# Layer 0 of a fused four-layer graph network: probabilities of six tiles turned by DMA instead of TensorE

**Profiler page.** The page is one execution under the profiler, slowest core; times in us unless marked ns, Lnnn a source line. Parts: engine busy times, 40 slices in busy tenths (PEclk is TensorE's granted clock), DMA queues, the critical chain, the costliest instruction groups (busy, mean ns, idle before and its releaser), DMA issues.

```text
span 144.6 us, 3320 instructions; the slowest of 8 cores (142.5 to 144.6 us)
## 1 busy us (share of the span) xinstructions
PE 126.1 (87%) x1193; PEld 100.2 (69%) x1193; DVE 112.9 (78%) x344; ACT 99.4 (69%) x194; POOL 52.3 (36%) x75
## 2 busy tenths in 40 slices
PE   5859999899997998989997849999489789999690
PEld 5734557475864767959996749999374467777690
DVE  0774799899889899883889659999757589878860
ACT  3146388978878576899785299940836997887830
POOL 2588035799500000552375000002580275652000
PEclk9995999999999999999999999999879999999999
DMA  4889999998000000000000000000000000002011
GB/s 97 191 167 129 131 160 168 136 211 167 0 0 0 0 5 0 0 9 0 5 0 0 5 0 0 0 7 2 0 0 0 0 5 0 0 5 73 0 39 43
DMA packets 12194, 6.33 MB, mean 44 GB/s; under 512 B 8720, under 2 KB 10896, under 8 KB 12176
## 3 DMA queue, kind: packets, MB, share of 16 engines
q1 hardware_dynamic: 11024, 4.00, 15.7%
q0 software_dynamic: 1152, 2.10, 9.9%
HBM read 5.57 MB, written 0.52 MB: 42 GB/s over the span
## 4 chain that ended last, share of the span: by engine, by line
PE 52%; DVE 21%; issue 9%; ACT 8%; DMA 3%; POOL 2%; SPq 0%; DVEq 0%; POOLq 0%; ACTq 0%
PE turned L986 7%; PE scores L558 5%; PE scores L560 4%; PE scores L559 4%; PE out_ps L558 3%; DMA xs<-in_x 3%; PE out_ps L560 3%; PE out_ps L559 3%; DVE z L1517 3%; DVE stats L1313 2%; DVE scores L1437 2%; DVE weighed_late L1517 2%; ACT probs L1214 2%; PE scores L970 2%; PE scores L966 1%
## 5 line engine op out<-in xcount | busy, mean ns | idle before, releaser
L612 POOL TENSOR_TENSOR rstd<-var_eps,minus_half 128x4 f32<-128x4 f32 (+2 forms) x12 | 9.9, 829 | 46.8 <-DVE minus_mean L1320 46.7
L1580 DVE TENSOR_TENSOR pT<-turned,pT 128x512 f16<-128x512 f32 x32 | 20.5, 682 | 3.7 <-ACT pT L1230 3.6
L1230 ACT ACTIVATE pT<-turned 128x512 f16<-128x512 f32 x32 | 17.4, 597 | 3.9 <-PE turned L986 3.9
L558 PE MATMUL out_ps<-val_hi,pT 128*128 128x128 f16 x112 | 19.5, 219 | 0.5 <-DVE xs L1594 0.5
L560 PE MATMUL out_ps<-val_hi,pT 128*128 128x128 f16 x112 | 19.5, 219 | 0.0
L559 PE MATMUL out_ps<-val_lo,pT 128*128 128x128 f16 x112 | 19.5, 219 | 0.0
L986 PE MATMUL turned<-ident,probs 128*128 128x128 f32 x128 | 17.0, 275 | 2.7 <-ACT probs L1214 1.6
L1214 ACT ACTIVATE probs<-z,exp_bias 128x1024 f32<-128x1024 f32 x16 | 18.5, 1155 | 0.0
L986 PEld LDWEIGHTS turned<-ident,probs 128*128 128x128 f32 x128 | 14.1, 141 | 5.1 <-ACT probs L1214 4.1
L1080 ACT ACTIVATE hn<-xs,norm_bias,rstd 128x128 f32<-128x128 f32 x20 | 8.3, 483 | 12.3 <-POOL norm_bias L619 12.3
L697 POOL TENSOR_TENSOR z<-z,minus 128x1024 f32<-128x1024 f32 x5 | 10.7, 2134 | 11.6 <-ACT z L1191 11.6
(11 more groups left out here) (272 smaller groups left out, 330.3 us busy)
## 6 DMA issues: line engine op xcount, KB each, us to landing
code<-in_adj POOLq DMA_DIRECT2D x8, 256.0 KB, 9.2
xs<-in_x SPq DMA_DIRECT2D x2, 256.0 KB, 3.8
w_later<-in_later SPq DMA_DIRECT2D x1, 384.0 KB, 7.3
w_early<-in_early SPq DMA_DIRECT2D x1, 256.0 KB, 5.6
out_x<-xs SPq DMA_DIRECT2D x1, 256.0 KB, 2.3
w_early<-in_early SPq DMA_DIRECT2D x1, 195.5 KB, 5.9
codeT<-code SPq DMA_TRANSPOSE x8, 3.6
out_x<-xs SPq DMA_DIRECT2D x1, 128.0 KB, 1.8
```

Source lines behind the costliest of these rows:

```text
L558: nc.tensor.matmul(psum, lhs[0], rhs[0], start=start, stop=False)
L612: ins = nc.gpsimd.tensor_tensor(rstd[:, b:e], var_eps[:, b:e], minus_half[:, b:e], ALU.pow)
L1230: nc.scalar.activation(pT_hi[:, g % 2, 4 * hf:4 * hf + 4, :], turned[:, hf, :].rearrange("p (j i) -> p j i", i=P), ACT.Copy).then_inc(pT_h ...
L1580: nc.vector.tensor_tensor(pT_lo[:, g % 2, 4 * hf:4 * hf + 4, :], turned[:, hf, :].rearrange("p (j i) -> p j i", i=P), pT_hi[:, g % 2, 4 * ...
```

**Old kernel.**

| quantity | value |
|---|---|
| time, median of 3 runs | 146.84 us (145.89 to 147.79) |
| profiled execution | 146.44 us; span of its slowest core 144.6 us |
| PE busy | 126.1 us (87%) |
| DVE busy | 112.9 us (78%) |
| ACT busy | 99.4 us (69%) |
| POOL busy | 52.3 us (36%) |
| exp of a tile, 128x1024, on ACT | 1155 ns |
| eviction of the high part, 128x512, on ACT | 597 ns |
| subtraction for the low part, 128x512, on DVE | 682 ns |
| the chain that ended last | PE 52%, DVE 21%, issue 9%, ACT 8% |

**Task.**

```python
h = relu(layernorm(x)); x = x + L0(h, adj)   # attention whose score form depends on the edge's type
h = relu(layernorm(x)); x = x + L1(h, adj)   # mean over neighbours, two projections, leaky relu
h = relu(layernorm(x)); x = x + L2(h, adj)   # attention, scores s_i + s_j
h = relu(layernorm(x)); x = x + L3(h, adj)   # attention, scores h A h^T

def L0(h, adj):                              # the layer that the change touches
    src, dst, val = h @ qw.T + qb, h @ kw.T + kb, h @ vw.T + vb
    scores = einsum('bnd,det,bme->bnmt', src, a, dst)
    s = leaky_relu(scores[n, m, adj[n, m]], 0.2)
    return softmax(s, axis=-1) @ val @ pw.T + pb
```

**Change tried.** For tiles 0 to 5 of layer 0 the probabilities are no longer turned by TensorE. ScalarE copies the row-major probabilities (128x1024, fp32) to fp16 (`crossed_hi`), GpSimd subtracts this from them for the low part (`crossed_lo`), both in unused parts of src_hi and src_lo, and SyncE's queue issues one DMA transpose for each part straight into pT, which has three buffers instead of two. This `cross` of tile t stands in step t+1 between the two halves of tile t+1. The relu of a tile goes to a buffer of its own. Tiles 6 and 7 and layer 3 go as before. The eight DMA transposes of the adjacency follow on the same queue behind the twelve new ones. A line of "..." is a part left out.

```diff
@@ -28,6 +28,9 @@
 LIFTS = 4
 WEIGHED_ON_POOL = ()
 WITNESSED_EARLY = ((4, "A"), (4, "C"))
+CROSSED = (0, 1, 2, 3, 4, 5)
+TURNS = 3
+ROWS_KEPT = 4
 Z = 4
 HINTED_ON_PE = R - 4
 HINTED = ("degree", 0, 2)
...
@@ -113,6 +116,8 @@
         beside.setdefault((r + (r > 0), "C"), []).append(("minus", r))
     for r, at in enumerate(WITNESSED_EARLY if not all_types else ()):
         beside.setdefault(at, []).insert(0, ("witness", r))
+    for t in CROSSED if not all_types else ():
+        beside.setdefault((t + 1, "B"), []).insert(0, ("cross", t))
 
 
     g0, g1, g2 = GROUPS[1]
...
@@ -280,7 +285,7 @@
         z = sb("z", [P, Z, N], F32)
         weighed_late = sb("weighed_late", [P, R, HALF], F32)
         probs = sb("probs", [P, 2, N], F32)
-        pT = sb("pT", [P, 2, 2, R, P], F16)
+        pT = sb("pT", [P, TURNS, 2, R, P], F16)
         pT_hi, pT_lo = pT[:, :, 0], pT[:, :, 1]
         s_j = sb("s_j", [P, N], F32)
         hw_hi = sb("hw_hi", [P, R, D + 1], F16)
...
@@ -363,6 +368,16 @@
         def weighed(hf, j):
 
             return z[:, :, :].rearrange("p a (h n) -> p (a h) n", n=HALF)[:, j, :] if hf == 0 else weighed_late[:, j, :]
+
+        def crossed_rows(t):
+
+            return src_hi[:, FIRST + t % ROWS_KEPT, :], src_lo[:, FIRST + t % ROWS_KEPT, :]
+
+        def relu_half(g, hf, all_types):
+
+            if all_types:
+                return probs[:, g % 2, hf * HALF:(hf + 1) * HALF]
+            return src_lo[:, FIRST + ROWS_KEPT + hf, :].bitcast(F32)
 
         def lifted(n):
             return probs[:, :, :].rearrange("p a (h n) -> p (a h) n", n=HALF)[:, n % LIFTS, :]
...
@@ -581,7 +599,13 @@
                         sp.dma_start(w_early[:, FOLDED * D:], early[:, FOLDED * D:]).then_inc(w_rest_in, 16)
                         sp.dma_start(w_later[:, :, :], later).then_inc(w_later_in, 16)
 
-                        for r in range(R) if not all_types else ():
+                        for t in CROSSED:
+                            for part, (made, rows) in enumerate(zip((crossed_hi, crossed_lo), crossed_rows(t))):
+                                if t >= TURNS:
+                                    sp.wait_ge(out_ready, t - TURNS + 1)
+                                sp.wait_ge(made, t + 1)
+                                sp.dma_start_transpose(pT[:, t % TURNS, part], rows).then_inc(crossed_in[t], 16)
+                        for r in range(R):
                             sp.wait_ge(adj_in[r], 16)
                             sp.dma_start_transpose(codeT[:, :, r * P:(r + 1) * P], code[:, r, :]
                                                    ).then_inc(adj_turned[r], 16)
...
@@ -644,6 +668,14 @@
                             nc.gpsimd.tensor_tensor(weighed(hf, j), weighed(hf, j),
                                                     codeT[:, j, hf * HALF:(hf + 1) * HALF], ALU.mult
                                                     ).then_inc(weighed_pool, 1)
+                        elif ev[0] == "cross":
+
+                            t = ev[1]
+                            hi, lo = crossed_rows(t)
+                            if t >= ROWS_KEPT:
+                                pool.wait_ge(crossed_in[t - ROWS_KEPT], 32)
+                            pool.wait_ge(crossed_hi, t + 1)
+                            nc.gpsimd.tensor_tensor(lo, probs[:, t % 2, :], hi, ALU.subtract).then_inc(crossed_lo, 1)
                         elif ev[0] == "own":
                             _, b, e = ev
                             pool.wait_ge(mean_done, e // 2 - R // 4)
...
@@ -970,14 +1002,14 @@
                                     mm = nc.tensor.matmul(bank, src_hi[:, kd, qs], hT_lo[:, ks], start=False, stop=True)
                                 mm.then_inc(dots_ready, 1)
 
-                        elif ev[0] == "turn":
+                        elif ev[0] == "turn" and ev[3] in turns:
                             _, layer, t, g = ev
                             pe.wait_ge(probs_ready, g + 1)
-                            if g == 0 and not all_types:
+                            if turns.index(g) == 0 and not all_types:
                                 pe.wait_ge(fold_lo, 2)
                             for hf in range(2):
-                                if g >= 1:
-                                    wait_pT(pe, g - 1, hf)
+                                if turns.index(g) >= 1:
+                                    wait_pT(pe, turns[turns.index(g) - 1], hf)
                                 if t == 0:
 
                                     wait_emptied(pe, [s for s in before(ev) if bank_of(s) == TURNED + hf])
...
@@ -993,7 +1025,9 @@
                                 wait_emptied(pe, [s for s in steps if s[0] == "wh" and s[1] == layer])
                                 if layer in (0, 3):
                                     pe.wait_ge(val_step, 2 * len([v for v in split_vals if v[0] <= layer]))
-                            if t < R - 1:
+                            if g not in turns:
+                                pe.wait_ge(crossed_in[g], 32)
+                            elif t < R - 1:
                                 wait_pT(pe, g, 0)
                                 wait_pT(pe, g, 1)
                             if g >= 1:
...
@@ -1134,10 +1168,10 @@
                             _, _, t, g = ev
                             hf = int(ev[0] == "front1")
                             act.wait_ge(picked, (2 * t + hf + 1) * (types - 1))
-                            if hf == 0 and g >= 2:
+                            if hf == 0 and g >= 2 and all_types:
                                 act.wait_ge(turned_ready, 2 * g - 2)
-                            nc.scalar.activation(probs[:, g % 2, hf * HALF:(hf + 1) * HALF], scores[:, 2 * hf, :],
-                                                 ACT.Relu, scale=4.0).then_inc(relu0, 1)
+                            nc.scalar.activation(relu_half(g, hf, all_types), scores[:, 2 * hf, :], ACT.Relu, scale=4.0
+                                                 ).then_inc(relu0, 1)
 
                         elif ev[0] == "front0" and ev[1] == 2:
 
...
@@ -1209,16 +1243,27 @@
                         elif ev[0] == "exp":
                             _, layer, t, g = ev
                             act.wait_ge(bias_ready, g + 1)
-                            if g >= R:
-                                act.wait_ge(turned_ready, 2 * g - 2)
+                            if g >= 2 and g - 2 not in turns:
+                                act.wait_ge(crossed_lo, g - 1)
+                            elif g >= R or g >= 2 and not all_types:
+                                act.wait_ge(turned_ready, 2 * turns.index(g - 2) + 2)
                             nc.scalar.activation(probs[:, g % 2, :], z[:, g % Z, :], ACT.Exp,
                                                  bias=exp_bias[:, g % 2:g % 2 + 1],
                                                  accum_out=row_sum[:, g % 4:g % 4 + 1]).then_inc(probs_ready, 1)
 
-                        elif ev[0] == "turn":
+                        elif ev[0] == "cross":
+
+                            t = ev[1]
+                            if t >= ROWS_KEPT:
+                                act.wait_ge(crossed_in[t - ROWS_KEPT], 32)
+                            act.wait_ge(probs_ready, t + 1)
+                            nc.scalar.activation(crossed_rows(t)[0], probs[:, t % 2, :], ACT.Copy
+                                                 ).then_inc(crossed_hi, 1)
+
+                        elif ev[0] == "turn" and ev[3] in turns:
                             _, layer, t, g = ev
-                            if g >= 2:
-                                act.wait_ge(out_ready, g - 1)
+                            if g >= TURNS:
+                                act.wait_ge(out_ready, g - TURNS + 1)
                             if layer == 2:
                                 act.wait_ge(turned_ready, 2 * g + 2)
                                 nc.scalar.activation(pT_whole(g)[:, 4:8, :],
...
@@ -1226,8 +1271,8 @@
                                                      ).then_inc(pT_act, 1)
                             else:
                                 for hf in range(2):
-                                    act.wait_ge(turned_ready, 2 * g + hf + 1)
-                                    nc.scalar.activation(pT_hi[:, g % 2, 4 * hf:4 * hf + 4, :],
+                                    act.wait_ge(turned_ready, 2 * turns.index(g) + hf + 1)
+                                    nc.scalar.activation(pT_hi[:, g % TURNS, 4 * hf:4 * hf + 4, :],
                                                          turned[:, hf, :].rearrange("p (j i) -> p j i", i=P),
                                                          ACT.Copy).then_inc(pT_hi_done, 1)
 
...
@@ -1258,7 +1303,7 @@
                     if hf == 0 and g >= Z:
                         dve.wait_ge(probs_ready, g - Z + 1)
                     dve.wait_ge(relu0, h + 1)
```

(29 more changed lines are left out.)

**Estimate beforehand.** It took layer 0's tile loop to be bound by PE, DVE and ACT tied in one cycle; +1.5, -2.0 and +0.7 summed to +0.2 us, giving 147.0 us, with 143.5 to 150.5 us holding it 8 times in 10.

**After the run.** Change in run time: +1.8%.

| | median | all runs |
|---|---|---|
| before | 146.37 us | 145.33 to 147.79 (4 runs) |
| changed | 148.65 us | 147.50 to 148.91 (4 runs) |

The ratio is 1.0175, with a 95% interval of 1.0125 to 1.0225: the change costs 1.75% (the medians differ by 2.3 us). That it is slower is clear of the noise; on which side of 2% it lies is not. In some executions, and nearly all of the last two experiments (there 156.03 us for the kernel before too), the chip held whole groups of cores at a lower granted clock to the end; those executions and cores are left out of the comparisons.

The account below looks back on a forecast made before the run.

Parts of the forecast that it names:

- the sum is +0.2 us: Layer 0 tile loop: +1.5 for the ACT copy, -2.0 for three tiles, +0.7 for the value split.
- nothing is saved there: Between tiles needing new queries, PE transposes and DVE subtractions are hidden beside the copy, relu, src_lo, scores chain: no saving.
- forecast 2.0: Three tiles of layer 0 where PE or DVE has the chain: each gains 0.4 to 0.9 us, together -2.0.
- forecast 2.2: Loss terms in layer 0's loop: +1.5 us for the ACT copy and +0.7 for GpSimd's low half before the value split.
- The value split behind tile 1's low half: Tile 1: GpSimd's low half, about 2.3 us, precedes the value split the first output waits for: +0.7 us.
- The ACT copy between two relus: Layer 0: the copy delays the second relu; about three tiles lose about 0.5 us each, +1.5.
- The DMA transposes: Layer 0: 1.3 us to issue, 3.6 to land; with copy and low half about 7.5 us, hidden in nearly two tiles.
- The fear that they land after 16.6 us beside the adjacency loads: Layer 0: late transposes stall outputs 0 and 1, about 151 us; chance 0.23 for slower by over 2%.
- The way to a faster kernel: Layer 0: if DVE's and PE's work order holds the loop, crossed tiles shorten 0.8 us: about 142.5 us; 0.17 for over 2% faster.

Follow-up runs that it names:

- the last two experiments: Changed kernel plus 19 unread matmuls in TensorE's idle stretches, adjacency transposes held back until output 7: 156.55 us; and the changed kernel unedited as control: 156.89 us.

**Why the prediction was right in its range and wrong in its cause.**

The prediction was 147.0 us, no change beyond 2%, with a sum of +0.2 us; measured were 148.65 us and a ratio of 1.0175 (1.0125 to 1.0225). The time lies in the range (143.5 to 150.5 us), but the loss between the medians, 2.3 us, is some ten times the sum, and its main part comes from the clock, which the prediction nowhere names: that the range held it is luck. Whether the change stays within 2%, as forecast, is left open by the interval.

- **Main cause.** TensorE's granted clock fell from its upper level (2.4 GHz, granted clock 1.00) to the lower (1.2 GHz) once or twice in layer 0 on every core, where before it never fell there. Ahead of it TensorE had stood idle: on the slowest core 2.3 us before the scores of tile 3, 2.4 us before output 0, 2.05 us before the scores of tile 6 (in the kernel before at most 0.97 us anywhere in the loop). The next scores matmuls then came 0.43 us apart instead of 0.21. From the first pick of tile 0 to the last addition of the layer the kernel before took 46.0 us on every core, the changed one 46.7 to 49.8, mean 47.8. With unread matmuls put into just these idle stretches, and nothing else changed, the clock stayed full in the loop and tile 0 to tile 7 took 36.0 us on all eight cores, as in the kernel before (36.0), against 36.3 to 39.3. On four cores that ran both kernels on the same chip undisturbed, the layer, by the same two marks, fell from a mean of 47.9 to 46.6 us with these matmuls (and with the adjacency's transposes held back, which nothing waits for). So of the 1.8 us that a mean core loses, some 1.3 are the clock, and it takes some 3 us from the slowest core (49.8 against 46.5 us). For the time of the whole kernel the matmuls alone show no clear gain (1.0104, 1.0053 to 1.0154, which overlaps 1.0175, 1.0125 to 1.0225); with the value split moved ahead as well it is 1.0028 (0.9995 to 1.006), clear of it.

- **The step that failed** is "the sum is +0.2 us": it added terms at a fixed rate of TensorE and had none for the clock. It counted the transposes as pure cost hidden beside the chain ("nothing is saved there"). What it took to be free was not: with them gone, TensorE had nothing to do while it waited for queries and values. The Trainium skill, page "TensorE: Matmul & The Clock Gate", part 1, says that the throttled state is the default and that activity releases it; the trace agrees, with 0.60 granted between 46 and 49 us on the slowest core after 2.05 us of idleness, and 1.00 in the kernel before.

- **Its sum for the tile loop at full clock was nearly right, its terms less so.** With unread matmuls in the idle stretches the periods from tile to tile were 4.8, 3.8, 5.1, 7.3, 4.6, 6.2 and 4.3 us, sum 36.0, against 4.8, 4.3, 4.6, 5.7, 5.5, 5.9 and 5.2, sum 36.0, before. Three periods shrank, by 0.6, 0.9 and 0.9, together 2.3 us (forecast 2.0). Three grew, by 0.5, 1.6 and 0.2, together 2.4 (forecast 2.2). These periods run from pick to pick of a tile's first half; counted from the first pick to the end of the scores of tile 7, the loop took 37.1 us against 36.7. This 0.4 us (stage 46.5 against 46.0) is what stays of the loss at full clock, for a forecast of 0.2.

- **The value split behind tile 1's low half**, forecast at 0.7 us, measured 0.7 us: 36.0 us with it there and 35.3 with it ahead, both at full clock. It is no term of its own, though: with the ACT copy moved behind both relus the loop took 35.3 us with the split in either place. Even with the split ahead, tile 3 to 4 took 6.6 us against 5.7, with TensorE idle for 1.7 us until the low half of tile 4's queries was there; why it comes later is open. What was not seen is that the stall of output 0 is idle time of TensorE: up to 2.4 us in which output 0 waited for the last value half, and two cores dipped right behind it, from 31 to 37 us.

- **The ACT copy between two relus**, forecast at 0.5 us in each of three tiles, was too dear. Moved behind both relus, it made tile 2 to 3 0.7 us shorter and tile 5 to 6 0.6 us longer. The loop took 0.7 us less with the value split left behind (35.3 against 36.0 us) and the same with the split ahead (35.3 in both). And the last transpose, leaving later, then kept TensorE idle for 1.5 us before output 5 instead of 0.5, so that the stage was 46.6 us on cores without a dip, no better than the 46.5 at full clock.

- **The DMA transposes** were forecast to fit: they did, at 1.23 us to issue and 3.1 us to land (forecast 1.3 and 3.6). In the changed kernel the last one had landed 0.2 to 1.6 us before output 5 began, and from the last scores matmul of tile 7 to the addition of that tile both kernels took 9.33 us on every core: they cost nothing there. The fear that they land after 16.6 us beside the adjacency loads did not come true (longest 5.6 us).

- **The way to a faster kernel**, 0.8 us less in every crossed tile, did not happen: only three periods shrank, and others grew. Even with the split ahead and the clock full, tile 0 to 7 took 35.3 us, 0.7 less than before, and the kernel came to 1.0028 (0.9995 to 1.006) of the time before. The freed 6.5 us of DVE and 4.3 us of PE were mostly not on the path.

**What to carry to other kernels.**

Before work is taken off TensorE, look at what it does in the waits that remain: if the work filled them, removing it can lower the granted clock, and the stretch after the wait runs at half speed. Read the granted clock by stretches on every core, since the dips fall on different cores at different times and the slowest core collects them; the mean over the kernel (0.976 before and 0.972 after on core 6) hides them. Unread matmuls in the waits are a way to find the share of the clock; they gave no kernel faster than the one before here, and where they waited for the loop's own work (in the places of the transposes) they cost 2.7% more than the change itself (1.0446 against 1.0175). And when work moves to an idle engine, check what else waits in its queue: 2.1 us on GpSimd pushed the value halves, which the first output needs, behind it.

**What the runs showed of the hardware.**

- The same program gives cores with and without a dip. In the run with the value split ahead, cores 0 and 1 both had PE busy for 0.66 us between 25 and 28 us; the one kept 1.00, the other was at 0.55 in the next 3 us. In the kernel before the stage had the same length on eight cores, 46.03 to 46.05 us.
- Filling the idle stretches with matmuls that nobody reads kept the clock at 1.00 from the first pick of tile 0 to that of tile 7 in all four kernels that had them, on every core that was compared. Which single idle stretch starts a dip isn't settled: with the split ahead, the 2.05 us before the scores of tile 6 were still there and no core had a dip after them.
- That ordinary matmuls hold the clock is shown; that transposes by TensorE do is not isolated. The Trainium skill, page "TensorE: Matmul & The Clock Gate", part 4, says that transposes don't count as busy in the same way; in the kernel before they stood in these places and the clock was 1.00, but its idle stretches were also shorter (0.97 us before the scores of tile 6). Its stretches without any matmul other than a transpose were 1.6 and 1.85 us before the scores of tiles 3 and 6, against 2.3 and 2.05 us in the changed kernel.
- A DMA transpose of 128x1024 fp16 within SBUF landed 3.0 to 3.3 us after its issue in all 269 cases behind 37 us, over nine profiles, in which no packet of instructions (8 or 16 KB) ran beside it. All 96 that took longer than 3.4 us, up to 5.7, had such a packet beside them; 68 had one and took 3.0 to 3.4 us all the same. Adding matmuls moves the fetch: for the last transpose of the loop it fell beside it in the three kernels with matmuls in the idle stretches (3.5 to 5.2 us) and never in the others (3.2 to 3.3 us). No run moved the fetch and nothing else.
